# Preparing two binarized FFN matrices in one stream beside the first chunk's attention

**Profiler page.** The page is one execution under the profiler, slowest core; times in us unless marked ns, Lnnn a source line. Parts: engine busy times, 40 slices in busy tenths (PEclk is TensorE's granted clock), DMA queues, the critical chain, the costliest instruction groups (busy, mean ns, idle before and its releaser), DMA issues.

```text
span 2206.5 us, 25327 instructions; the slowest of 8 cores (2192.3 to 2206.5 us)
## 1 busy us (share of the span) xinstructions
PE 1807.0 (82%) x8310; PEld 706.6 (32%) x8310; DVE 957.3 (43%) x1372; ACT 1081.5 (49%) x1225; POOL 236.1 (11%) x274
## 2 busy tenths in 40 slices
PE   2423576898999989999897789888989898988797
PEld 0101232333433343333342234333433343333343
DVE  1577557466016540344505760466035630444502
ACT  0543068552467635777253215552567545777230
POOL 1000120012100130000110011002101030000300
PEclk9555698899999999999998899999999999999899
DMA  9744047001200012010030103001301011000010
GB/s 191 168 115 148 0 107 256 12 27 39 67 29 31 27 37 78 1 39 20 20 95 20 38 20 86 29 20 39 77 20 39 20 48 48 20 20 20 31 46 38
DMA packets 49854, 120.83 MB, mean 55 GB/s; under 512 B 6336, under 2 KB 22720, under 8 KB 49728
## 3 DMA queue, kind: packets, MB, share of 16 engines
q1 hardware_dynamic: 37248, 106.37, 15.0%
q0 software_dynamic: 12480, 12.85, 4.1%
HBM read 110.94 MB, written 20.97 MB: 60 GB/s over the span
## 4 chain that ended last, share of the span: by engine, by line
PE 65%; DVE 13%; ACT 8%; issue 7%; DMA 5%; POOL 1%; DVEq 0%; ACTq 0%; SPq 0%; POOLq 0%
PE pF L436 19%; PE pSW L424 8%; PE pSX L424 8%; PE pO L389 7%; DVE lrec L679 5%; ACT Pp L511 5%; PE pO L391 4%; PE pO L345 4%; PE pSW L370 4%; PE pSX L370 3%; PE pSW L401 3%; PE pSX L401 2%; DMA vwTs<-vwT 2%; DMA Vt<-w2t 2%; DVE Vt L592 1%
## 5 line engine op out<-in xcount | busy, mean ns | idle before, releaser
L436 PE MATMUL pF<-sw2s,hbuf 128*128 128x512 fp8e4 x2048 | 520.8, 393 | 4.7 <-DVE tmp L711 4.5
L511 ACT ACTIVATE Pp<-pSW,negmc 128x1024 bf16<-128x1024 f32 (+3 forms) x352 | 355.5, 1010 | 205.5 <-PE pO L391 126.1
L657 DVE TENSOR_TENSOR Pp<-Pp,tri 128x256 bf16<-128x256 bf16 x256 | 77.2, 307 | 737.3 <-ACT Pp L511 736.4
L511 ACT ACTIVATE Pp<-pSX,negmc 128x1024 bf16<-128x1024 f32 (+3 forms) x288 | 273.8, 951 | 192.7 <-PE pSX L372 108.3
L389 PE MATMUL pO<-Pp,Vt 128*65 128x512 bf16 (+3 forms) x640 | 245.2, 383 | 111.5 <-DVE Pp L657 109.3
L436 PEld LDWEIGHTS pF<-sw2s,hbuf 128*128 128x128 bf16 x2048 | 204.0, 101 | 239.2 <-issue 39.6
L424 PE MATMUL pSW<-OTf,sw1b 128*128 128x512 bf16 x1024 | 241.1, 390 | 17.7 <-DMA sw1b<-sw1scr 12.0
L391 PE MATMUL pO<-Pp,Vt 128*65 128x512 bf16 (+3 forms) x640 | 233.7, 365 | 0.0
L424 PE MATMUL pSX<-OTf,sw1b 128*128 128x512 bf16 x1024 | 231.5, 379 | 0.0
L679 DVE RECIPROCAL lrec<-lrec 128x512 f32<-128x512 f32 x64 | 214.6, 3353 | 11.8 <-DVE lrec L663 11.8
L728 POOL TENSOR_TENSOR st<-st,consts 128x1 f32<-128x1 f32 x64 | 44.3, 693 | 1394.1 <-DVE st L604 1394.1
(11 more groups left out here) (123 smaller groups left out, 1822.2 us busy)
## 6 DMA issues: line engine op xcount, KB each, us to landing
sw1b<-sw1scr SPq DMA_DIRECT2D x64, 512.0 KB, 3.3
x<-hs SPq DMA_DIRECT2D x32, 512.0 KB, 3.5
Vt<-w1t SPq DMA_DIRECT2D x32, 512.0 KB, 5.4
Vt<-w2t SPq DMA_DIRECT2D x32, 512.0 KB, 5.1
out<-x SPq DMA_DIRECT2D x32, 512.0 KB, 2.6
xT<-hsT POOLq DMA_DIRECT2D x8, 1024.0 KB, 11.7
sw1scr<-sw1b SPq DMA_DIRECT2D x32, 128.0 KB, 4.8
vwTs<-vwT POOLq DMA_DIRECT2D x1, 2048.0 KB, 41.0
```

The costliest lines, as they stand in the source:

```text
L436: mm = e.matmul(pF[:, 512 * half:512 * half + 512], hbuf[:, hc, 128 * tt:128 * tt + 128], sw2s[:, hc, 512 * half:512 * half + 512], start= ...
L511: e.activation(halves(P[:])[:, :, c0:TC], halves(bank[:])[:, :, c0:TC], AF.Exp, bias=negmc[:, 0:1]).then_inc(sem["act_exp"], 1)
L657: e.tensor_tensor(P[:, :, c0:c0 + 128], P[:, :, c0:c0 + 128], tri[:].unsqueeze(1).to_broadcast([128, 2, 128]), op=ALU.mult).then_inc(sem[" ...
```

**Starting point.**

| | before |
|---|---|
| median of 3 runs | 2290.02 us |
| lowest, highest | 2203.62 us, 2347.0 us |
| the profiled execution, its own time | 2208.03 us |
| its span (slowest core; cores 2192.3 to 2206.5) | 2206.5 us |
| granted TensorE clock, mean of each core | 0.913 to 0.917 of full |
| PE matmul busy | 1807.0 us (82%) |
| ACT busy | 1081.5 us (49%) |
| DVE busy | 957.3 us (43%) |
| POOL busy | 236.1 us (11%) |
| HBM read, written | 110.94 MB, 20.97 MB |

**Task.**

```python
latent = jnp.einsum('btc,rc->btr', hidden_states, basis_w)
lt = jnp.einsum('btr,hrs->bhts', latent, head_mats)
att = jnp.einsum('bhts,bus->bhtu', lt, latent) * (1.0 / math.sqrt(R))
att = softmax(where(causal, att, -inf))
v = (hidden_states @ v_w.T + v_b)          # per head
y = (att @ v) @ o_w.T + o_b
x = layernorm(x + y)
# FFN: w1 is 4096 x 1024, w2 is 1024 x 4096
bw = mean(abs(w), axis=1, keepdims=True) * sign(w)
h = gelu(x @ bw1.T + b1)
x = layernorm(x + h @ bw2.T + b2)
# x: 16 x 2048 x 1024, float32
```

**Modification.** The two preparations become one stream of 64 tiles that starts with the value projections. The even tiles of the first matrix are added up by GpSimd, the odd ones by VectorE, each in accumulators of its own (two of each, in turn), and the sums over the partitions are matmuls with a column of ones that give the result one column per 128 outputs. VectorE's absolute value is a bitwise and on int32. Attention of chunk 0 has 24 tiles filled in, two more come before each of the four output projections and two after each of the four transposes, and the rest beside the first FFN layer. The value weights come in two halves, and the projections of chunk 0 do all first halves first. The output weights, the bias rows, the residual tiles and the next chunk's input are loaded later, inside attention.

```diff
-    def prep(kind):
+    def prep():
         for i in range(AHEAD):
-            put(kind + "load", 0, i)
-        for i in range(FC):
-            if i + AHEAD < FC:
-                put(kind + "load", 0, i + AHEAD)
-            put(kind, 0, i)
+            put("wload", 0, i)
+        for i in range(2 * FC):
+            if i + AHEAD < 2 * FC:
+                put("wload", 0, i + AHEAD)
+            put("w1" if i < FC else "w2", 0, i)
+            if i % CC == 3 and CC < i < FC:
+                put("w1sum", 0, i // CC - 1)
+            if i % CC == 5 and CC < i < FC:
+                put("w1col", 0, i // CC - 1)
+            if i == FC - 1:
+                put("w1sum", 0, 3)
+                put("w1col", 0, 3)
+                put("fold")
             yield
-        put(kind + "end")
+        put("w2end")
...
+            if c == 0 and (kind, p, j) == ("S", 1, 0):
+                put("late")
+            if c == 0 and kind == "S" and p == 4:
+                put("xres", 0, j)
+            if c == 0 and (kind, p, j) == ("S", 6, 0):
+                put("xt", 1)
...
-    for tt in range(TT):
-        put("xres", 0, tt)
     put("latent", 0)
-    fills.append(prep("w1"))
+    fills.append(prep())
     for g in range(8):
-        put("vproj", 0, g)
+        put("vproj", 0, 2 * (g % 4) + g // 4, g)
         fill(1)
     put("bound", 0)
     for c in range(NC):
-        if c + 1 < NC:
-            put("xt", c + 1)
         if c:
+            put("xt", c + 1) if c + 1 < NC else None
             fills.append(ffn2(c - 1))
-        attention(c, FC if c == 0 else TT * FC // 2)
-        drain()
+        attention(c, FC - 8 if c == 0 else TT * FC // 2)
+        if c:
+            drain()
         for tt in range(TT):
             if c == 0:
+                fill(2)
                 put("addob", 0, tt)
             put("oproj", c, tt)
...
             put("turn", c, tt)
+            if c == 0:
+                fill(2)
...
             put("w1blk", 0, 1)
-            fills.append(prep("w2"))
...
# TensorE
-            elif st.kind == "w1" and st.a % CC == CC - 1:
-                w.wait_ge(sem["dve_al1"], st.a // CC)
-                alpha_sums(ones32)
+            elif st.kind == "w1sum":
+                b = st.a
+                w.wait_ge(sem["dve_abs"], 4 * (b + 1))
+                w.wait_ge(sem["pool_abs"], 4 * (b + 1))
+                w.wait_ge(sem["dve_norms"], 1)
+                w.wait_ge(sem["dve_al1"], b)
+                for k in range(CC):
+                    e.matmul(pF[:, k:k + 1], acc_d[b % 2][:, 128 * k:128 * k + 128], ones32[:, 0:1],
+                             start=True, stop=False)
+                    mm = e.matmul(pF[:, k:k + 1], acc_p[b % 2][:, 128 * k:128 * k + 128], ones32[:, 0:1],
+                                  start=False, stop=True)
+                mm.then_inc(sem["pe_alpha"], 1)
...
# VectorE
-                link(e.scalar_tensor_tensor(tile, tile, -1.0, tile, op0=ALU.mult, op1=ALU.max))
+            tile = wst[i % 4].bitcast(I32)
...
+            link(e.tensor_scalar(tile, tile, 0x7FFFFFFF, None, op0=ALU.bitwise_and))
...
-            elif st.kind == "w1":
-                b = st.a // CC
-                abs_sum(st.a, CC, b)
-                if st.a % CC == CC - 1:
-                    w.wait_ge(sem["pe_alpha"], b + 1)
-                    for k in range(CC):
-                        link(e.scalar_tensor_tensor(diag, pF[:, 128 * k:128 * k + 128], 1.0 / C, id32, op0=ALU.mult,
-                                                    op1=ALU.mult, accum_out=al1c[:, CC * b + k:CC * b + k + 1]))
+            elif st.kind == "w1" and st.a % 2:
+                i, b = st.a, st.a // CC
+                acc = acc_d[b % 2]
+                absolute(i)
...
+                    e.tensor_add(acc, acc, wst[i % 4]).then_inc(sem["dve_abs"], 1)
+            elif st.kind == "w1col":
+                w.wait_ge(sem["pe_alpha"], st.a + 1)
+                e.tensor_scalar(al1c[:, CC * st.a:CC * st.a + CC], pF[:, 0:CC], 1.0 / C, None,
+                                op0=ALU.mult).then_inc(sem["dve_al1"], 1)
...
# GpSimd
-                    e.dma_start(out=vwTs[:], in_=vwT.rearrange("(cc p) co -> p cc co", p=128)).then_inc(sem["d_vw"], 16)
-                    e.dma_start(out=owTs[:], in_=owT.rearrange("(cc p) co -> p cc co", p=128)).then_inc(sem["d_ow"], 16)
+                    for i in range(2):
+                        e.dma_start(out=vwTs[:, :, 512 * i:512 * i + 512], in_=vwT[:, 512 * i:512 * i + 512].rearrange(
+                            "(cc p) co -> p cc co", p=128)).then_inc(sem[f"d_vw{i}"], 16)
...
+            elif st.kind == "late":
+                e.dma_start(out=owTs[:], in_=owT.rearrange("(cc p) co -> p cc co", p=128)).then_inc(sem["d_ow"], 16)
+            elif st.kind == "w1" and st.a % 2 == 0:
+                i, b = st.a, st.a // CC
+                acc = acc_p[b % 2]
+                w.wait_ge(sem["act_abs"], i // 2 + 1)
...
+                    e.tensor_tensor(acc, acc, wst[i % 4], op=ALU.add).then_inc(sem["pool_abs"], 1)
...
# transfers (SP)
-                w.wait_ge(sem["d_vw"], 16)
+                w.wait_ge(sem["d_vw0"], 16)
                 w.wait_ge(sem["act_sign"], i - 3)
-                w.wait_ge(sem["dve_abs"], i - 3)
...
+                w.wait_ge(sem["pool_abs"], min(16, (i - 4) // 2 + 1))
+                w.wait_ge(sem["dve_abs"], (i - 3) // 2 if i < FC + 4 else 16 + i - 3 - FC)
```

More of the change, by code:

```diff
@@ L10 @@
 FP8 = mybir.dt.float8e4
+I32 = mybir.dt.int32
 AF = mybir.ActivationFunctionType
@@ L160, in plan @@
             if c + 1 < NC:
-                put("vproj", c + 1, 2 * tt)
+                put("vproj", c + 1, 2 * tt, 2 * tt)
             put("turn", c, tt)
+            if c == 0:
+                fill(2)
             if tt == 0:
@@ L165, in plan @@
             if c + 1 < NC:
-                put("vproj", c + 1, 2 * tt + 1)
+                put("vproj", c + 1, 2 * tt + 1, 2 * tt + 1)
         for tt in range(TT):
@@ L189 @@
     "act_sq", "act_sign", "act_abs", "act_lat", "act_latsq", "act_n2", "act_v", "act_q", "act_exp", "act_keep",
-    "act_gelu", "act_out",
+    "act_gelu", "act_out", "pool_abs",
     "dve_const", "dve_iota", "dve_vbrep", "dve_hm", "dve_norms", "dve_smax", "dve_bias",
@@ L195 @@
     "pool_iota", "pool_sqrt", "pool_ob", "pool_rstd1", "pool_nmr1", "pool_b2", "pool_rstd2", "pool_nmr2", "pool_chain",
-    "d_small", "d_bias", "d_hm", "d_bw", "d_vw", "d_ow", "d_xt", "d_sg0", "d_sg1", "d_sg2", "d_sg3",
+    "d_small", "d_bias", "d_hm", "d_bw", "d_vw0", "d_vw1", "d_ow", "d_xt", "d_sg0", "d_sg1", "d_sg2", "d_sg3",
     "d_sg4", "d_sg5", "d_sg6", "d_sg7",
@@ L287, in build_program @@
     vbrep = hbuf[:].rearrange("p a b -> p (a b)")[:, 7168:7168 + 1024].rearrange("p (k m) -> p k m", k=CC)
+    acc_d = [hb32[:, 4096 + C * i:4096 + C * (i + 1)] for i in range(2)]
+    acc_p = [hb32[:, 6144 + C * i:6144 + C * (i + 1)] for i in range(2)]
     vt32 = Vt[:, 8 * H * 65:16 * H * 65].bitcast(F32)
@@ L309, in tensor_program @@
         seen = collections.Counter()
[L311 to L316, removed]
         for st in steps:
@@ L323, in tensor_program @@
                 for i in range(2):
-                    mm = e.matmul(pO[0:1, 512 * i:512 * i + 512], ones64[:], sqhm[:, 512 * i:512 * i + 512],
+                    mm = e.matmul(pF[0:1, 512 * i:512 * i + 512], ones64[:], sqhm[:, 512 * i:512 * i + 512],
                                   start=True, stop=True)
@@ L329, in tensor_program @@
                 w.wait_ge(sem["d_bw"], 32)
-                w.wait_ge(sem["dve_norms"], 1)
                 w.wait_ge(sem["dve_praw"], PAIRS * c)
@@ L338, in tensor_program @@
             elif st.kind == "vproj":
-                g = st.a
-                tt, half = g // 2, g % 2
-                w.wait_ge(sem["d_vw"], 16)
-                w.wait_ge(sem["act_n2"], c + 1 if half else 0)
+                g, bank = st.b, st.b % 2
+                tt, half = st.a // 2, st.a % 2
+                w.wait_ge(sem[f"d_vw{half}"], 16)
+                w.wait_ge(sem["act_n2"], c + 1 if bank else 0)
                 w.wait_ge(sem["act_v"], 8 * c + g - 1 if g > 1 else 0)
                 for k in range(CC):
-                    mm = e.matmul(pO[:, 512 * half:512 * half + 512], xT[:, k, 128 * tt:128 * tt + 128],
+                    mm = e.matmul(pO[:, 512 * bank:512 * bank + 512], xT[:, k, 128 * tt:128 * tt + 128],
                                   vwTs[:, k, 512 * half:512 * half + 512], start=(k == 0), stop=(k == CC - 1))
@@ L440, in tensor_program @@
                     mm.then_inc(sem["pe_f2"], 1)
-            elif st.kind == "w1" and st.a % CC == CC - 1:
-                w.wait_ge(sem["dve_al1"], st.a // CC)
-                alpha_sums(ones32)
-            elif st.kind == "w1end":
+            elif st.kind == "w1sum":
[10 more added lines that the diff above has]
+                mm.then_inc(sem["pe_alpha"], 1)
+            elif st.kind == "fold":
+                w.wait_ge(sem["d_ow"], 16)
```

(95 more changed lines are left out.)

**Forecast.** The prediction took VectorE and the weight transfers, not TensorE, to pace the first 390 of 2206.5 us. Start 20, attention 31 and first FFN layer 11, less 8 in the middle, take 54 off 2204: 2150 us, range 2110 to 2195.

**Outcome.** The kernel now needs 1.6% less time.

The changed kernel took 2167.45 us (median of 4 runs, 2166.62 to 2169.26). Its ratio to the kernel before is 0.9839, 95% interval 0.9819 to 0.9858: 1.6% or 36 us faster, a real gain, but within 2%. The forecast was 2150 us. Some runs of the kernel before and of the experiments were disturbed and several per cent longer; ratios and the times compared here rest on the undisturbed ones, for the kernel before those at 2204 us.

The account below looks back on a forecast made before the run.

Parts of the forecast that it names:

- 20 us for the start: Kernel start: deferring about 7 MB of early transfers and halving the value weights starts attention 20 us sooner.
- a pair takes 15 us, eight take 120 us, against 151: Chunk 0 attention: with three tiles a pair instead of four, eight head pairs take 120 us, 31 us saved.
- the many small fp32 matmuls of the sums: Attention pairs: TensorE's partition sums of the first matrix, allowed 1.5 us within each pair's 15 us.
- The price behind it: Attention before the change: VectorE's sums cost 12 us a pair, the difference between normalizations 21.9 and 9.8 us apart.
- The strongest objection: Slow GpSimd and VectorE additions, in-order queues stopping TensorE: attention gains nothing, middle loses 25 us, time stays 2200 us.
- the 8 allowed: Between output projection, layer norm and transposes: sixteen tiles there, with VectorE and ScalarE on the path, lose 8 us.
- 11 us saved beside the first FFN layer: First FFN layer of chunk 0: keeping 16 of 32 second-matrix tiles takes 75 us instead of 86.5, 11 us saved.

**Why the forecast missed, and where the time came from.**

The forecast was 2150 us, 54 us less than before; 36 us came (2167.45 us, ratio 0.9839, interval 0.9819 to 0.9858), under the 2% that it thought more likely than not. The range of 2110 to 2195 us held the time. By stretch of the profiled runs, which differ by 38.8 us, the start gave 8.6 us more than forecast, attention 17.5 less, the first FFN layer 5.4 more and the stretch between them 11.7 less, 15.2 less in sum: some errors cancelled.

**The main cause of the gain is the start.** The first score matmul of attention runs at 60.7 us instead of 89.3, 28.6 us of the 38.8 us by which the profiled spans differ. With the output weights, bias rows, residual tiles and next input loaded at the start again, and all else of the change kept, the first score came at 78.6 us and the kernel took 2182.89 us, 15 us more. With these transfers alone moved in the kernel before, the first score came at 75.0 us, 14.2 us sooner, and the time fell by 0.4%, 9 us. So the transfers explain 14 to 18 us of the 28.6. The other 10.7 us come with the rest of the change; the traces show there that the value weights' first half lands sooner, and that the first block's partition sum and readout, which ran from 78.8 to 85.8 us right ahead of the softmax bound, no longer stand before it. No run told these two apart. The forecast had 20 us for the start: right mechanism, size a third too small.

**The step that failed is "a pair takes 15 us, eight take 120 us, against 151".** (A pair is one of attention's eight head pairs, and ends with its normalization, the reciprocal of its row sums.) From the first score to the last normalization the stretch went from 160.7 to 147.2 us, 13.5 us saved instead of 31. The kernel before was 9.7 us slower here than the price set for it (160.7 against 151), which alone would have raised the gain; the changed one was 27.2 us slower than its price (147.2 against 120), and 31 + 9.7 - 27.2 = 13.5. The 27.2 us are these:

- The last pair, 16.5 us. The pair in which the first matrix ends carries its last additions, a sum over the partitions (7.0 us), and the bias fold on TensorE (6.2 us): 31.5 us after the change, 31.8 before. The forecast counted it as 15 us, and before as 21.9, which is the other 9.7. Shortening the sums to an eighth made this pair 24.9 us.
- The sums on TensorE. The forecast allowed 1.5 us a pair for "the many small fp32 matmuls of the sums", 12 us in all; a sum took 7.0 us and there are four. Three of them stand in the chain of the six ordinary pairs behind the first: those three pairs took 17.3 us on average, the three without a sum 15.4, near the forecast's 15. Together the six are 8 us over.
- The first pair took 17.7 us, 2.7 more.

The price behind it, that VectorE's sums made a filled pair 12 us longer, was right only in part. By their own lengths VectorE's side work in a pair was 8.9 us (four additions of 1.23, two absolute values of 1.22, half a readout of 3.1); another 1.9 us was half of the 3.8 us sum on TensorE, which every other pair held in its chain together with the readout: these pairs took 25.7 us and the others 18.2. After the change VectorE's side work is 2.9 us (1.5 additions of 1.23, 1.5 absolute values of 0.69), 6.0 less, and the pair takes 16.3 us, 5.6 less. That the two numbers are alike is partly luck: what was cut from VectorE beyond that did not come off the chain one for one. Three runs each took one cost of the fill away. With TensorE's sums cut to an eighth, attention from the first to the last normalization took 121.7 us instead of 129.5; with GpSimd's additions cut to one column, 125.7; with VectorE's absolute values and additions cut to one column, 125.2 us, though VectorE was busy 12 us less. Of that, the six ordinary pairs gave only 1.2, 0.7 and 1.4 us; the rest came in the last pair. These are readings of one core; by the medians of the eight cores attention took 120.2, 123.7 and 122.9 us instead of 129.1, and the six ordinary pairs gave 2.6, 3.2 and 3.6 us. Each run gave 7 to 8 us of the whole time, by middle values whose intervals touch or overlap that of the changed kernel.

**No single cost paces the pairs; several paths of nearly the same length do.** With VectorE's work cut, a pair with a sum kept its 17.9 us, because TensorE's sum stood in its chain; with the sums cut, VectorE's work stood there instead. And on the core read here the third normalization came in all three runs at 111.9 to 113.1 us, no sooner than the 111.9 of the changed kernel, though the first came 1.6 to 1.8 us sooner: the chains hold 14.5 to 17.5 us there for the transfer of a tile, beside the 2 MB of output weights that the change had moved into attention. What is left under all of these is each pair's own order of dependent steps on three engines, at a granted clock of 0.50, which is TensorE's 1.2 GHz level. How the remaining difference to the 8.5 to 11.1 us of an unfilled pair divides among ScalarE's signs, the lock, the sums and the transfers was not separated, and no run cut two of them at once.

**The strongest objection held in part.** It said that GpSimd's and VectorE's additions slow each other and that in-order queues stop TensorE, so attention would gain nothing and the middle lose 25 us. VectorE's multiplication did go from 692 to 1866 ns beside GpSimd, but removing that gave 3.8 us of attention. The stretch from the last normalization to the first FFN matmul, the middle, grew from 43.9 to 63.6 us, 19.7 instead of the 8 allowed, so this term was mis-sized too; the first block of the first matrix's signs was issued behind tiles of the second matrix, and once it was put ahead the first FFN matmul came 9 us sooner, about half of the 19.7.

**Moving half of the second matrix gave nothing.** The forecast had 11 us saved beside the first FFN layer and 8 us lost in the middle. The layer's stretch fell by 16.4 us, the middle grew by 19.7. With those first sign blocks fetched ahead of the output projections the kernel still took 2166.97 us: the 9 us were lost again in the layer. The tiles are paced by transfers, ScalarE and VectorE, and cost their time wherever they stand in this stretch.

**What to carry to other kernels.**

At a kernel's start, ask which transfers the first dependent work needs and issue only those: deferring 6.3 MB (the forecast said 7) was worth 15 to 18 us here, and the lighter preparation 13.5 us of attention. Then ask what the deferred transfers will run beside. Cut the span at events that both kernels share, and look at every distance between them: an average over four hid that pairs with a sum took 7.5 us more than those without, and left out the one of 31.8 us that the change would only move. And the busy time of a side job is a fair price only while its engine alone paces the stage; where a second path is nearly as long, cutting the first gives back only the difference.

**What the runs showed of the hardware.**

VectorE operations with two inputs that started behind a GpSimd addition ended 0.6 to 1.1 us after it: 0.69 us became 2.55 us, and 1.22 became 3.27 us. The integer absolute value as a bitwise and took 0.69 us for 128x1024, where the multiply-and-max form took 1.22 us. A one-column fp32 matmul is two instructions with a 0.33 us weight load each at the 0.50 clock; 16 such matmuls in a row took 7.0 us. A 512 KB tile took 14.5 to 17.5 us from issue to landing beside a 2 MB transfer, against a median of 5.8 us over the first 110 us of the changed kernel.
